# A fused macaron block (FFN, attention, FFN): the down product of one last-FFN range is ordered by half, and all priorities are redone

## What was changed

Range q = 2 (`OUTER`) lists its down products in another order. Before: for each m, half 0 (tiles 0 and 1) and half 1 (tiles 2 and 3). After: half 0 of all six m, each listed with its hidden block, and then half 1 of all six m. The waits on `y_done` are counted for the new order by `downs`. HH(3, m) waits for D(2, m, 1), which now comes behind all of half 0. Every number of `RANK` is another.

```diff
--- before.py
+++ after.py
@@ -33,6 +33,7 @@
 PROBS = 4
 BANKS = 8
 PREFIX = 3
+OUTER = (2,)
 BY_TANH = (False, False, True, True, False)
 PIECES = 3
 WARMING = (22, 12)
@@ -63,6 +64,11 @@
 R0 = sums_before(HALVES)
 Y0 = sums_before([MH * n for n in HALVES])
 WO0 = sums_before(HALVES[2:])
+
+
+def downs(q, m, h):
+
+    return Y0[q] + (h * MH + m + 1 if q in OUTER else m * HALVES[q] + h + 1)
 
 
 def cols_of(norm):
@@ -135,16 +141,17 @@
 
 
 
-RANK = {"FFN": (29483.4, 15537.4, 29, 73555.5, 68310.4), "DOWN": (-8877.3, 56640.6, -1589003.9, 74868.2, -33037.4),
-        "V": (83369.0, 75944.3),
-        "MX": (68310.4, -180635.2, 71493.5, 69585.3, -134231.4, -44052.6, -64509.7, -25753.4, -21943.1, -43826.0, -40237.4, -20207.7),
-        "S": (74764.4, 130871.9, -40879.8, -103529.5, -5661.0, -20208.6, 69586.7, -5659.0, 30829.2, -50776.7, 3057.6, 8384.7),
-        "PV": (85151.1, 173142.8, -135385.3, -35568.5, 86234.5, 50613.5, 29483.8, -32847.5, 86177.3, 54987.7, 68310.4, -218614.8),
-        "WO": (140, 879050.4, 40869.5), "RR": 80182.6, "QK": (-10135.6, -21205.4), "OT": -30041.6, "TO": 52044.9,
-        "LN": (-27988.4, 86101.2, -40879.9, -20209.7, 74765.8, 74765.5, 815.6), "MR": (16616.6, -17888.8, 42682.2),
-        "EX": (87143.0, 75943.7, -47371.9), "SI": (-5660.7, 3159.0, -22590.1, 75941.5, 74765.6),
-        "HM": (-20210.2, 816.1, 77547.3, 74777.1, -43823.0), "BUSY": 69,
-        "MOST": {"MX": 63, "S": 65, "G": 32, "U": 177}, "HELD": {"MX": 76178.3, "S": 66321.6}, "LOW": 44}
+RANK = {"FFN": (98627.2, 27475.9, 68, 73908.2, -45287.3),
+        "DOWN": (-222206.8, 47756.5, -1637635.1, -5995.3, -104613.0), "V": (73459.2, 96571.7),
+        "MX": (-30560.5, -304941.1, 3190.7, -8223.7, -212646.5, -87387.5, -82564.2, -83119.2, 35048.4, -95528.1, -46085.9, -19680.2),
+        "S": (39232.5, 58025.7, -54043.3, -145055.0, -12683.4, -46586.6, 12751.5, -14533.5, -23029.9, 3224.0, 18188.8, -45287.0),
+        "PV": (-12470.9, 58367.1, -130983.7, -14358.1, 84193.3, 124537.8, 51905.7, 9674.8, 66576.1, 51905.0, 111800.8, 84197.1),
+        "WO": (112, 763378.0, 100504.5), "RR": 50009.2, "QK": (-84465.3, 1671.1), "OT": -38700.5, "TO": 56412.6,
+        "LN": (-1680820.3, 161232.2, 84191.4, -1702162.8, 151850.4, 41648.2, -70301.3),
+        "MR": (61474.5, -27712.3, 46115.0), "EX": (46117.0, 46121.8, 53244.3),
+        "SI": (-130979.2, 4527.1, 22732.9, -1686771.1, 53240.5),
+        "HM": (53244.5, -114338.1, -1711304.9, -173611.2, 58342.2), "BUSY": 66,
+        "MOST": {"MX": 47, "S": 66, "G": 7, "U": 180}, "HELD": {"MX": 86254.6, "S": 69321.6}, "LOW": 28}
 
 
 class Plan:
@@ -394,9 +401,13 @@
                 add("gpsimd", ("HL", q, m), 119 + 2.27 * cols, 1, after=[("HH", q, m)])
             else:
                 add("vector", ("HL", q, m), 76 + 1.04 * cols, 1, after=[("HH", q, m)])
-            for h in range(HALVES[q]):
+            for h in range(1 if q in OUTER else HALVES[q]):
                 add("tensor", ("D", q, m, h), 475, RANK["FFN"][q] - RANK["DOWN"][q],
                     after=[("HL", q, m), ("HW", 2, m // 2), ("BR",)], banks=0 if m else 1)
+        for m in range(MH):
+            for h in range(1, HALVES[q] if q in OUTER else 1):
+                add("tensor", ("D", q, m, h), 475, RANK["FFN"][q] - RANK["DOWN"][q],
+                    after=[("HL", q, m)], banks=0 if m else 1)
         for h in range(HALVES[q]):
             add("vector", ("RE", q, h), 600, 1, after=[("D", q, MH - 1, h)], frees=[(("D", q, 0, h), None)])
             if q >= 2:
@@ -823,7 +834,7 @@
                     q, m = k
                     pool.wait_ge(hhi_done, q * MH + m + 1)
                     if q:
-                        pool.wait_ge(y_done, Y0[q - 1] + (m + 1) * HALVES[q - 1])
+                        pool.wait_ge(y_done, downs(q - 1, m, HALVES[q - 1] - 1))
                     n = cols_of(norm_of(q))
                     nc.gpsimd.tensor_tensor(h_lo[:, m, 0:n], h_sb[:, m % 3, 0:n], h_hi[:, m, 0:n],
                                             ALU.subtract).then_inc(hlo_done, 1)
@@ -895,7 +906,7 @@
                     q, m = k
                     act.wait_ge(h_done, q * MH + m + 1)
                     if q:
-                        act.wait_ge(y_done, Y0[q - 1] + (m + 1) * HALVES[q - 1])
+                        act.wait_ge(y_done, downs(q - 1, m, HALVES[q - 1] - 1))
                     w = cols_of(norm_of(q))
                     nc.scalar.copy(h_hi[:, m, 0:w], h_sb[:, m % 3, 0:w]).then_inc(hhi_done, 1)
                 elif kind == "Q0":
@@ -1062,14 +1073,14 @@
 
                     q, m = k
                     dve.wait_ge(hhi_done, q * MH + m + 1)
-                    dve.wait_ge(y_done, Y0[q - 1] + (m + 1) * HALVES[q - 1])
+                    dve.wait_ge(y_done, downs(q - 1, m, HALVES[q - 1] - 1))
                     n = cols_of(norm_of(q))
                     nc.vector.tensor_tensor(h_lo[:, m, 0:n], h_sb[:, m % 3, 0:n], h_hi[:, m, 0:n],
                                             ALU.subtract).then_inc(last_low, 1)
                 elif kind == "RE":
 
                     q, h = k
-                    dve.wait_ge(y_done, Y0[q] + (MH - 1) * HALVES[q] + h + 1)
+                    dve.wait_ge(y_done, downs(q, MH - 1, h))
                     lo = TILES[norm_of(q)][0] + 2 * h
                     tiles = slice(lo, lo + 2)
                     row = x[:, tiles, :].rearrange("p i c -> p (i c)")
```

## What the kernel has to compute

```python
def block(x):                                   # x: (8, 1024, 256), f32
    x = x + 0.5 * ffn(layernorm(x))             # hidden 768, weights int32 / 127
    x = x + attention(layernorm(x))             # 16 heads, q and k of 3 numbers a head, causal
    x = x + 0.5 * ffn(layernorm(x))
    return x

def ffn(x):
    return (silu(x @ wg.T) * (x @ wu.T)) @ wd.T

def attention(x):
    q3, k3, v = heads(x @ wq), heads(x @ wk), heads(x @ wv)     # head sizes 3, 3, 16
    scores = (q3 @ k3.T) * scale + (q3 . dir)[:, None] * (k3 . dir)[None, :]
    return softmax(causal(scores)) @ v @ wo
```

## Where the time went without the edit

| | before |
|---|---|
| Time, median of 3 (us) | 221.65 (221.54 to 221.93) |
| Time of the profiled execution (us) | 221.52 |
| Span of its slowest core (us) | 219.7 |
| Spans of the eight cores (us) | 218.0 to 219.7 |
| TensorE matmul busy | 212.2 us, 97% |
| VectorE busy | 168.9 us, 77% |
| ScalarE busy | 139.6 us, 64% |
| GpSimd busy | 55.5 us, 25% |

### Its profile

How to read it: one execution, slowest core, us unless ns; L and a number is a source line. 1 busy time by engine, 2 the same in 40 slices (tenths; PEclk the granted TensorE clock), 3 DMA queues, 4 the chain that set the end, 5 groups by cost and what they waited for, 6 DMA issues and landing times.

```text
span 219.7 us, 5240 instructions; the slowest of 8 cores (218.0 to 219.7 us)
## 1 busy us (share of the span) xinstructions
PE 212.2 (97%) x1936; PEld 131.8 (60%) x1936; DVE 168.9 (77%) x394; ACT 139.6 (64%) x290; POOL 55.5 (25%) x114
## 2 busy tenths in 40 slices
PE   7996999999999999999999999999999999999993
PEld 2454898877755544443554446466444455699992
DVE  4785587544999989899899999988999943267273
ACT  2562634464344868749688879686998788837450
POOL 1473670349013101101101200300841011006210
PEclk9997899999999999999999999999999999999999
DMA  5984000000002322000000000000000000000023
GB/s 113 274 247 126 0 4 0 0 3 1 0 3 70 106 97 84 3 0 3 0 3 0 3 3 3 3 0 0 3 0 3 0 4 3 1 3 0 0 98 101
DMA packets 8482, 7.50 MB, mean 34 GB/s; under 512 B 1704, under 2 KB 8456, under 8 KB 8456
## 3 DMA queue, kind: packets, MB, share of 16 engines
q1 hardware_dynamic: 8456, 7.14, 11.2%
HBM read 5.10 MB, written 2.04 MB: 33 GB/s over the span
## 4 chain that ended last, share of the span: by engine, by line
PE 88%; DMA 4%; SPq 3%; DVE 2%; issue 1%; ACT 0%
PE banks L1148 25%; PE banks L1345 17%; PE banks L1289 15%; PE banks L1302 11%; PE banks L1239 10%; DMA x<-x_in 4%; PE banks L1356 3%; SPq L710 2%; PE banks L1203 2%; PE banks L1322 2%; PE banks L1261 1%; PE banks L1310 1%; PE banks L1330 1%; PE banks L1313 1%; SPq L702 1%
## 5 line engine op out<-in xcount | busy, mean ns | idle before, releaser
L943 ACT ACTIVATE probs<-banks 128x512 f32<-128x512 f32 (+2 forms) x160 | 77.9, 570 | 18.6 <-PE banks L1302 11.2
L1097 DVE TENSOR_REDUCE maxima<-banks 128x1 f32<-128x512 f32 (+3 forms) x128 | 67.1, 580 | 6.1 <-PE banks L1302 4.6
L1148 PE MATMUL banks<-x_hi,w_hi 128*128 128x512 f32 (+1 forms) x120 | 42.4, 373 | 0.5 <-DVE x_lo L1040 0.5
L1148 PE MATMUL banks<-x_lo,w_hi 128*128 128x512 f32 (+1 forms) x120 | 40.5, 358 | 1.7 <-issue 1.7
L1345 PE MATMUL banks<-probs,v_aug 128*32 128x256 f32 (+3 forms) x576 | 39.0, 385 | 0.0
L828 POOL TENSOR_TENSOR h_lo<-h_sb,h_hi 128x512 fp32r<-128x512 f32 (+1 forms) x24 | 27.3, 1154 | 28.4 <-ACT h_hi L900 28.1
L1289 PE MATMUL banks<-k_rows,q_rows 30*128 30x512 bf16 (+3 forms) x192 | 30.5, 329 | 0.0
L1289 PE MATMUL banks<-q_rows,k_rows 30*128 30x256 bf16 (+3 forms) x288 | 30.4, 273 | 0.0
L1097 DVE TENSOR_REDUCE maxima_own<-banks 128x1 f32<-128x256 f32 (+2 forms) x64 | 27.5, 477 | 1.6 <-PE banks L1302 1.2
L1148 PEld LDWEIGHTS banks<-x_lo,w_hi 128*128 128x128 f32 x120 | 23.2, 194 | 4.8 <-issue 2.4
L1148 PEld LDWEIGHTS banks<-x_hi,w_hi 128*128 128x128 f32 x120 | 23.3, 194 | 4.6 <-DVE x_lo L1040 1.3
(11 more groups left out here) (96 smaller groups left out, 250.2 us busy)
## 6 DMA issues: line engine op xcount, KB each, us to landing
out<-x SPq DMA_DIRECT2D x4, 256.0 KB, 2.2
rows_dram<-qk_parts SPq DMA_DIRECT2D x6, 144.0 KB, 2.3
w_f<-w_gate SPq DMA_DIRECT2D x3, 256.0 KB, 5.4
w_f<-w_up SPq DMA_DIRECT2D x3, 256.0 KB, 5.8
w_f<-w_down SPq DMA_DIRECT2D x3, 256.0 KB, 7.6
x<-x_in SPq DMA_DIRECT2D x4, 128.0 KB, 3.5
x<-x_in SPq DMA_DIRECT2D x1, 512.0 KB, 8.7
q_rows<-rows_dram SPq DMA_DIRECT2D x4, 128.0 KB
```

The source lines that it names most:

```text
L943: nc.scalar.activation(probs[:, unit % PROBS, j, 0:n], bank(("S", a, u, j))[:, 0:n], ACT.Exp).then_inc(exp_done, 1)
L1097: last = nc.vector.tensor_reduce(to, bank(("MX", a, u, j))[:, o:o + n], AX_X, ALU.max)
L1148: op = nc.tensor.matmul(to, stationary, moving, start=(first and k == 0), stop=(last and k == len(ops) - 1))
```

## Expected

The prediction took TensorE to bound the kernel. From 221.65 us it took 0.5 us for the hole at the end and put the regrouping by new ranks at 0, giving about 221.1 us, with a range of 219.0 to 223.1 us.

## Timing with the edit

Change in run time: +0.86%.

| | before | after |
|---|---|---|
| Time, median (us) | 221.79 (221.54 to 222.08, 4 runs) | 223.96 (223.16 to 225.34, 4 runs) |
| Ratio to before | | 1.0086, interval 1.0047 to 1.0124 |
| Time of the profiled execution (us) | 221.52 | 223.88 |
| Span of its slowest core (us) | 219.7 | 222.1 |
| TensorE matmul busy | 212.2 us, 97% | 213.0 us, 96% |

What follows compares the result with a forecast made beforehand.

Steps and rivals of the forecast that it cites:

- The new ranks change how score matmuls of four heads are grouped: Across the program: the new ranks change score grouping and TensorE's switches between kinds of work; put at 0, spread 1.5 us.
- The way to the slower side: Attention: half 0 holds a PSUM bank among score blocks; TensorE waits or runs fewer heads; 223.1 us, chance of slower 0.33.
- TensorE sets the end: Whole kernel: TensorE bounds it, busy 30.00 of 30 us in the middle and 20.00 of 20 us in the last stretch.
- A down product costs the same anywhere: Down products: 0.118 us each beside other work, 0.123 us each in a run of 36, so moving them wins nothing itself.
- Moving half 0 to the attention stretch: Attention: half 0 moves there, shortening nothing by itself, taking one bank earlier instead of two late, leaving less for the end.
- The hole of 1.1 us at the end: Between the last two down-product runs, 213.55 to 214.66: about half may close if range 3 and 4 are fed better, -0.5 us.

## Looking back

### Why the prediction was wrong

The forecast was 221.1 us with a range of 219.0 to 223.1, faster at 46%. Measured were 223.96 us, slower by 0.9%, outside the range.

- **Main cause.** The new priorities, by themselves, cost 0.85 us of the 1.13 us that every core at full clock lost: with the old order of the down products and the new priorities the stretch from the last up product of the first FFN range to the last down product took 189.15 us, in the kernel before 188.30 us, in the changed one 189.43 us. Most of this arises at 116 to 178 us of the attention: with the new task order there alone the stretch took 189.00 us (+0.70). Score products had stood between two products with V in steps of four heads side by side, of 0.33 us; now five stood there in two steps of together 0.54 us, and a product with V waited for ScalarE. That the task order of this stretch costs 0.70 us is shown by that run; that it does so by these two is read from the traces (3.88 us for 3.33 us up to 127 us) and not tested apart. The changed kernel is 0.99 us behind at 178 us, ahead of every down product of the reordered range, so that this much is the priorities' alone; only behind it do the two parts of the change mix (the reorder costs 0.74 us under the old priorities and 0.28 us under the new ones).
- **The step that failed: "The new ranks change how score matmuls of four heads are grouped ...; no row prices this, and I put it at 0."** It was the largest term, at about +0.3 us up to 116 us and +0.7 us from there to 178 us. The full change of ranks is a change of the whole program behind 51 us, and an even bet on its sign wasn't the same as no cost. The way to the slower side that the prediction named, with a time of 223.1 us, is half borne out: score groups did become thinner. But it had them thinned by half 0 holding a bank among the scores, and half 0 never stood there.
- **TensorE sets the end: right.** It is busy 29.91 of 30 us and 20.00 of 20 us in the stretches looked at. That it shows as busy says nothing of how much it gets done, and that is where most of the loss sat: of the 1.1 us, 0.9 us more are counted as busy for the same matmuls.
- **A down product costs the same anywhere (0.118 to 0.123 us a matmul): right as a row, wrong as an argument that the reorder is free.** What the reorder changes is whom the product releases. With the reorder alone the stretch took 189.04 us (+0.74): the next range's hidden copies and a PSUM bank waited for half 1, which came last. Under the new priorities it adds 0.28 us, all at the first down product of range 3.
- **"Moving half 0 to the attention stretch": did not happen.** The down products of that range still have the lowest priority of all (68 + 1,637,635 after, 29 + 1,589,004 before), which puts them behind everything else that can start, and all twelve ran behind the attention scores, from 200.7 us on in the slowest core. Listing a task earlier among tasks of its kind doesn't lift its rank.
- **The hole of 1.1 us at the end, worth 0.5 us if half of it closes: the size came out, by luck.** What was read as a hole was a gap in the chain, in which TensorE ran other down products; its own stop was worth about 0.34 us between the starts of two products. It closed whole, and for a reason that the prediction didn't have: VectorE now makes the `h_lo` block that this product needs ahead of a residual add, and no longer behind it. The lag fell from 1.65 us at 209.9 us to 1.13 us at the end, 0.43 us of that at this one product. Other terms ate it.
- **What the terms give:** ranks up to 116 us +0.29, from 116 to 178 us +0.70, reorder +0.28, and -0.14 as what is left of the ranks behind 178 us (0.85 - 0.29 - 0.70), in which the closed stop is contained: together +1.13 us.
- **The rest of the measured 2.2 us is not explained by the change as surely.** The time is that of the slowest core, and this is a core whose granted clock fell at about 21 us, ahead of anything that the change moves, behind a wait of 3.1 us where TensorE's program branches (1.7 us on the slowest core before). In the four runs of the changed kernel 14 of 32 core spans had such a fall (a mean clock of 0.992 or less), in 27 runs of the kernel before 47 of 216. A kernel that differs from the changed one in the place of one group of score tasks, and is as slow between the same two products (189.46 us), took 223.11 us and had 19 of 72. So the changed kernel itself probably stands nearer to 223.1 than to 224 us; four runs can't settle it, and whether the code's place in memory has a part was not tried. The sign doesn't hang on this: over all runs the cores without such a fall took 219.4 us in the changed kernel and 218.4 us in the kernel before.

### What to carry to other kernels

When every engine is scheduled from one list of ranks, a new list is a new program: read it as a reordering of everything and price it by how many steps its parallel small products take, not by the busy share of the engine, which is 96 to 97% either way. A product that costs the same everywhere is still not free to move: look at what waits for it, that is which buffer and which bank it frees. And before mending a visible wait, see what the engine would wait for next: putting one group of score tasks back, which took away 0.72 us of early loss, gained nothing in the end, as TensorE then waited for VectorE. A gap in the chain isn't a gap of the engine either: look at the engine's own instructions before pricing it.

### What the runs showed of the hardware

All eight kernels measured here have, on each of their cores, a stop of 0.9 to 3.1 us at the branch in TensorE's program (waits for issue at the first matmuls behind it). In one execution of the kernel before, cores 1 and 0 stopped alike, for 1.7 us. These are core 1's and core 0's stretches of 1 us (the granted clock is the third number from the end):

```profile
17.00:18.00 1.00, 0.28 (x2) 0.00 (x0) 1.00 (x6) 0.00 (x0) 0.00 (x0) 1.00 0.90 279
18.00:19.00 1.00, 0.03 (x1) 0.04 (x1) 0.27 (x4) 0.00 (x0) 0.00 (x0) 1.00 0.78 233
19.00:20.00 1.00, 1.00 (x4) 0.83 (x5) 0.00 (x0) 0.51 (x2) 0.83 (x3) 0.84 0.38 87
20.00:21.00 1.00, 1.00 (x4) 0.80 (x3) 0.05 (x1) 1.00 (x3) 0.92 (x1) 0.50 0.07 18
...
23.00:24.00 1.00, 1.00 (x5) 0.82 (x5) 1.00 (x2) 0.17 (x1) 0.99 (x1) 0.95 0.00 0
```

```profile
17.00:18.00 1.00, 0.17 (x1) 0.00 (x0) 1.00 (x7) 0.00 (x0) 0.00 (x0) 1.00 0.62 144
18.00:19.00 1.00, 0.15 (x1) 0.16 (x2) 0.15 (x3) 0.00 (x0) 0.11 (x1) 1.00 0.90 276
...
20.00:21.00 1.00, 1.00 (x6) 0.81 (x5) 0.17 (x1) 0.95 (x2) 0.79 (x1) 1.00 0.28 67
```

Core 1 fell to half (1.2 GHz) after the stop, in the stretch 19 to 20 us, and was back at 2.4 GHz in that of 23 to 24 us; core 0 stayed at 2.4 GHz. Core 1's span is 219.7 us and core 0's 218.2 us, so that the fall costs 1.5 us between these two (about 1.3 us against the mean of the six full-clock cores), and one such core sets the time of the launch. The Trainium skill, page "TensorE: Matmul & The Clock Gate", section "What's actually happening", names the same two levels, 1.2 GHz after idling and 2.4 GHz after work, and these rows agree on the levels; that a stop alike does not bring the fall on every core is what they add. Also unexpected was how alike the cores at full clock are: 0.02 to 0.06 us standard deviation over 188 us, which made differences of 0.3 us readable where the launch times had intervals of 0.4% and more.
